# Four graph layers: the adjacency normalised once per group, one VectorE operation per hop, square sums by transposes, the message bias on VectorE

### What is the reference?

```python
# layer 0: the mean square of the hidden row, for an RMS norm
agg = epsilon * x + einsum('bnm,bmd->bnd', adjacency, x)
h = einsum('bnd,dh->bnh', agg, W1) + b1
h = silu(h * rsqrt(mean(square(h), axis=-1) + 1e-6) * rms_weight)
# layer 1: messages, weighted by exp(-distance) * adjacency, then a GRU
msg = relu(x @ w_msg.T + b_msg)
x_nmp = einsum('bnm,bmd->bnd', A, msg)
# layer 2: three hops with the row-normalised adjacency
adj_norm = adj / (adj.sum(axis=2, keepdims=True) + 1e-9)
curr = h_trans
out = conv_w[0] * curr
for k in range(1, 4):
    curr = einsum('bnm,bmo->bno', adj_norm, curr)
    out = out + conv_w[k] * curr
```

### What was edited?

The reciprocal row sums of a group are transposed and spread over all partitions (`spread_inverse`), and the adjacency is multiplied by them once (`normal_adjacency`). The hops use this product, so that VectorE has one operation over the whole group for each: a multiply-add by the constant `prop_k` for the first, a plain addition for the others. The small operation that scaled the reciprocals is gone. The column sums of the product tile are now four transposes a group and one reduction on VectorE. The matmul with the message bias is gone; VectorE adds the bias into the `msg` tile, and ScalarE applies the ReLU there in place. The orders of calls on all engines are different; of them two stretches are shown. The rest of the orders and the list of semaphores are left out.

```diff
@@ -186,8 +186,8 @@
         prop_sum, prop_mean = sb("prop_sum", [P, 1]), sb("prop_mean", [P, 1])
         code_w = sb("code_w", [P, 2, ROWS])
         gate_b, half_gate_b, half_bhn = sb("gate_b", [P, 2]), sb("half_gate_b", [P, 2]), sb("half_bhn", [P, 1])
-        row_sum, row_inv, row_inv3 = (sb(n, [P, GROUPS, G]) for n in ("row_sum", "row_inv", "row_inv3"))
-        ms, r_rms = sb("ms", [P, GROUPS, G]), sb("r_rms", [P, GROUPS, G])
+        row_sum, row_inv = (sb(n, [P, GROUPS, G]) for n in ("row_sum", "row_inv"))
+        ms, r_rms, square_sum = (sb(n, [P, GROUPS, G]) for n in ("ms", "r_rms", "square_sum"))
         hc_hi, hc_lo = (sb(n, [P, GROUPS, 2, G, PADDED + 2], F32R) for n in ("hc_hi", "hc_lo"))
         factor_points = sb("factor_points", [P, 2, GROUPS, 2, P])
         factor, points_lr = factor_points[:, 0], factor_points[:, 1]
@@ -204,6 +204,12 @@
         staging = factor_points[:].rearrange("p f k s n -> p (f k s) n")
         even_full, hh_full = staging[:, 0:EVEN_TAPS], staging[:, EVEN_TAPS:EVEN_TAPS + PRODUCTS - HH]
         conv1_full = staging[:, EVEN_TAPS + PRODUCTS - HH]
+
+        def normal_at(k):
+            return factor_points[:, :, k].rearrange("p f s n -> p f (s n)")
+
+        def in_halves(ap):
+            return ap.rearrange("p (f s) n -> p f (s n)", f=2)
         def column(name, k=0, n=1):
             first, count = FIRST_COL[name]
@@ -302,8 +308,7 @@
             def square_sums(k):
                 until(pe, "prod", k)
                 for g in range(G):
-                    last = pe.matmul(bank_a(k)[:, 0, g:g + 1], tile("agg", k)[:, g, :], ones[:, 0:1], start=True,
-                                     stop=True)
+                    last = pe.transpose(bank_a(k)[:, g, :], tile("agg", k)[:, g, :], ident[:])
                 last.then_inc(sem["sums"], 1)
@@ -370,10 +375,8 @@
                 until(pe, "hc", k)
                 until(pe, "hc_hi", k)
                 pe.wait_ge(set_dve, DVE_ROWS)
-                pe.matmul(bank_b(k), bias_rows[:], over_graphs(msg_b[:]), start=True, stop=False,
-                          skip_group_check=True)
                 for g in range(G):
-                    last = pe.matmul(bank_b(k)[:, g, :], tile("x1", k)[:, g, :], msg_w[:], start=False,
+                    last = pe.matmul(bank_b(k)[:, g, :], tile("x1", k)[:, g, :], msg_w[:], start=(g == 0),
                                      stop=(g == G - 1), skip_group_check=True)
                 last.then_inc(sem["msg_ps"], 1)
@@ -461,7 +464,15 @@
                               flat(tile("xc_lo", k)), False, True
                               ).then_inc(sem[("r_gate_ps", "z_gate_ps", "n_gate_ps")[gate]], 1)
+            def spread_inverse(k):
+                until(pe, "tz", k)
+                pe.wait_ge(sem["row_inv"], 2 * (k + 1))
+                for g in range(G):
+                    last = pe.transpose(bank_b(k)[:, g, :], row_inv[:, k, g:g + 1].to_broadcast([P, P]), ident[:])
+                last.then_inc(sem["inv_ps"], 1)
+
             def y1_t(k):
+                until(pe, "at_n", k)
                 until(pe, "y1", k)
                 for g in range(G):
                     last = pe.transpose(bank_b(k)[:, g, :], tile("tz", k)[:, g, :], ident[:])
@@ -478,7 +489,7 @@
                 until(pe, ("ht", "t2", "t1")[n - 1], k)
                 if n == 2:
                     until(pe, "x2_rows", k)
-                by_graph(pe, (bank_a, bank_b, bank_a)[n - 1](k), lambda g: tile("at", k)[:, g, :],
+                by_graph(pe, (bank_a, bank_b, bank_a)[n - 1](k), lambda g: factor_points[:, g // 2, k, g % 2],
                          lambda g: tile(("ht", "t2", "t1")[n - 1], k)[:, g, :]
                          ).then_inc(sem[("hop1_ps", "hop2_ps", "hop3_ps")[n - 1]], 1)
@@ -665,8 +677,8 @@
                 nc.scalar.activation(tile("edge", k), bank_a(k), ACT.Exp, scale=-1.0).then_inc(sem["edge"], 1)
             def message(k):
-                until(act, "msg_ps", k)
-                nc.scalar.activation(tile("msg", k), bank_b(k), ACT.Relu).then_inc(sem["msg"], 1)
+                until(act, "msg_sum", k)
+                nc.scalar.activation(tile("msg", k), tile("msg", k), ACT.Relu).then_inc(sem["msg"], 1)
             def nmp_high(k):
                 until(act, "nmp_ps", k)
@@ -833,7 +845,9 @@
             def mean_square(k):
                 until(dve, "sums", k)
-                V.tensor_scalar(ms[:, k], bank_a(k)[:, 0, 0:G], sum_b[:], RMS_EPS, ALU.add, ALU.max
+                V.tensor_reduce(square_sum[:, k], bank_a(k), AX_X, ALU.add).then_inc(sem["ms"], 1)
+                dve.wait_ge(sem["ms"], 2 * k + 1)
+                V.tensor_scalar(ms[:, k], square_sum[:, k], sum_b[:], RMS_EPS, ALU.add, ALU.max
                                 ).then_inc(sem["ms"], 1)
             def normalise(k, c):
@@ -945,6 +959,11 @@
                 V.tensor_tensor(tile("right_own", k), over_graphs(factor[:, k, 1, :]),
                                 column("own", 0, G).unsqueeze(2).to_broadcast([P, G, P]), ALU.mult
                                 ).then_inc(sem["right_own"], 1)
+
+            def message_sum(k):
+                until(dve, "msg_ps", k)
+                dve.wait_ge(late_in, 16 * LATE_LOADS)
+                V.tensor_tensor(tile("msg", k), bank_b(k), over_graphs(msg_row), ALU.add).then_inc(sem["msg_sum"], 1)
             def nmp_low(k):
                 until(dve, "xn_hi", k)
@@ -995,6 +1014,12 @@
                 until(dve, "y1_ps", k)
                 statistics(1, k, bank_b(k))
+            def normal_adjacency(k):
+                until(dve, "inv_ps", k)
+                dve.wait_ge(at_in[k], 16 * loads_of[k])
+                V.tensor_tensor(normal_at(k), in_halves(bank_b(k)), in_halves(tile("at", k)), ALU.mult
+                                ).then_inc(sem["at_n"], 1)
+
             def scaled_h(k):
                 until(dve, "in_ps", k)
                 until(dve, "r1", k)
@@ -1004,15 +1029,13 @@
             def hop(k, n):
                 until(dve, ("hop1_ps", "hop2_ps", "hop3_ps")[n - 1], k)
                 until(dve, ("w2h", "w1h", "w0h")[n - 1], k)
+                to, psum = tile(("t2", "t1", "prop")[n - 1], k), (bank_a, bank_b, bank_a)[n - 1](k)
                 if n == 1:
-                    until(dve, "row_inv3", k)
-                inverse = row_inv3 if n == 1 else row_inv
-                for g in range(G):
-                    last = V.scalar_tensor_tensor(
-                        out=tile(("t2", "t1", "prop")[n - 1], k)[:, g, :],
-                        in0=(bank_a, bank_b, bank_a)[n - 1](k)[:, g, :], scalar=inverse[:, k, g:g + 1],
-                        in1=tile(("w2h", "w1h", "w0h")[n - 1], k)[:, g, :], op0=ALU.mult, op1=ALU.add)
-                last.then_inc(sem[("t2", "t1", "prop")[n - 1]], 1)
+                    V.scalar_tensor_tensor(out=to, in0=psum, scalar=column("prop_k", 3), in1=tile("w2h", k),
+                                           op0=ALU.mult, op1=ALU.add).then_inc(sem["t2"], 1)
+                else:
+                    V.tensor_tensor(to, psum, tile(("w1h", "w0h")[n - 2], k), ALU.add
+                                    ).then_inc(sem[("t1", "prop")[n - 2]], 1)
             def leaky_relu(k):
                 until(dve, "prop", k)
@@ -1147,13 +1170,9 @@
             def row_inverse(k):
                 until(dve, "row_sum", k)
-                V.tensor_scalar(row_sum[:, k], row_sum[:, k], ROW_SUM_EPS, None, ALU.add).then_inc(sem["row_eps"], 1)
-                until(dve, "row_eps", k)
+                V.tensor_scalar(row_sum[:, k], row_sum[:, k], ROW_SUM_EPS, None, ALU.add).then_inc(sem["row_inv"], 1)
+                dve.wait_ge(sem["row_inv"], 2 * k + 1)
                 V.reciprocal(row_inv[:, k], row_sum[:, k]).then_inc(sem["row_inv"], 1)
-                until(dve, "row_inv", k)
-
-                V.tensor_scalar(row_inv3[:, k], row_inv[:, k], column("prop_k", 3), None, ALU.mult
-                                ).then_inc(sem["row_inv3"], 1)
             def set_gram(k):
                 dve.wait_ge(set_pe, PE_GRAM)
@@ -1238,7 +1259,7 @@
                 return Q.tensor_tensor(to, base, minus_half[:], ALU.pow)
             def rms(k):
-                until(pool, "ms", k)
+                pool.wait_ge(sem["ms"], 2 * (k + 1))
                 powers(ms[:, k], r_rms[:, k]).then_inc(sem["r_rms"], 1)
             def norm(k, n):
@@ (the order of calls on VectorE, first lines)
-            low(0); set_gram(0); set_gram_b(0); product(0); low(1); mean_square(0); set_prop(0); low(2)
-            set_prop_w(0); low(3); product(1); normalise(0, 0); mean_square(1); normalise(0, 1); set_bn(0)
-            product(2); normalise(0, 2); product(3); mean_square(2); set_conv1(0); normalise(0, 3); set_conv2(0)
+            low(0); set_gram(0); set_gram_b(0); product(0); low(1); set_prop(0); mean_square(0); low(2)
+            set_prop_w(0); set_bn(0); product(1); product(2); normalise(0, 0); low(3); mean_square(1)
```

(93 more changed lines are left out.)

43 lines of the change are left out of this document (11 added, 32 removed).

### What did one profiled run look like?

How to read it: one execution, slowest core, us unless ns; L and a number is a source line. 1 busy time by engine, 2 the same in 40 slices (tenths; PEclk the granted TensorE clock), 3 DMA queues, 4 the chain that set the end, 5 groups by cost and what they waited for, 6 DMA issues and landing times.

```text
span 171.9 us, 3419 instructions; the slowest of 8 cores (171.1 to 171.9 us)
## 1 busy us (share of the span) xinstructions
PE 165.3 (96%) x1207; PEld 151.4 (88%) x1207; DVE 124.5 (72%) x399; ACT 100.4 (58%) x209; POOL 74.5 (43%) x75
## 2 busy tenths in 40 slices
PE   7999999999999999999999999999999998899991
PEld 7999899789999999988979899988998798788781
DVE  0267599998762892652828964857899899999993
ACT  2055596899268556346865524393551695835482
POOL 0259560319406056071002261618593635657732
PEclk9999999999999999999999999999999999999999
DMA  5899902000001000000000000000000000000024
GB/s 139 227 301 314 307 26 67 0 0 2 0 4 61 0 4 0 0 2 4 0 0 4 0 0 0 6 0 0 2 6 0 0 0 0 4 0 2 0 102 146
DMA packets 4769, 7.42 MB, mean 43 GB/s; under 512 B 656, under 2 KB 2448, under 8 KB 4752
## 3 DMA queue, kind: packets, MB, share of 16 engines
q1 hardware_dynamic: 4320, 6.85, 12.8%
q10 hardware_dynamic: 432, 0.35, 0.9%
HBM read 6.15 MB, written 1.05 MB: 42 GB/s over the span
## 4 chain that ended last, share of the span: by engine, by line
PE 71%; DVE 11%; issue 6%; POOL 6%; ACT 3%; POOLq 1%; DVEq 0%
PE banks L215 13%; PE banks L216 13%; PE banks L217 13%; PE banks L329 8%; PE banks L221 8%; PE banks L554 3%; DVE stats L853 3%; PE banks L376 2%; PE banks L305 2%; PE banks L543 2%; POOL work L1281 2%; POOL work L1292 1%; POOL rstd L1238 1%; DVE mv L859 1%; PE banks L357 1%
## 5 line engine op out<-in xcount | busy, mean ns | idle before, releaser
L221 PE MATMUL banks<-work 128*128 128x128 f32 x192 | 25.6, 279 | 1.5 <-DVE work L1011 1.2
L221 PEld LDWEIGHTS banks<-work 128*128 128x128 f32 x192 | 23.5, 191 | 3.6 <-DVE work L1011 2.4
L1238 POOL TENSOR_TENSOR rstd<-ve,minus_half 128x4 f32<-128x4 f32 x15 | 17.1, 1140 | 20.9 <-DVE ve L863 20.6
L1011 DVE SCALAR_TENSOR_TENSOR work<-banks,row_inv,work 128x128 f32<-128x128 f32 x48 | 13.5, 342 | 3.5 <-PE banks L221 3.0
L329 PE MATMUL banks<-w,work 128*128 128x128 f32 x128 | 15.9, 276 | 0.0
L329 PEld LDWEIGHTS banks<-w,work 128*128 128x128 f32 x128 | 15.3, 192 | 0.6 <-issue 0.2
L226 ACT ACTIVATE halves<-banks 128x512 fp32r<-128x512 f32 x16 | 9.4, 595 | 10.8 <-PE banks L221 10.7
L215 PE MATMUL banks<-halves,wt_hi 128*128 128x512 f32 x36 | 14.9, 415 | 0.2 <-ACT work L688 0.2
L217 PE MATMUL banks<-halves,wt_lo 128*128 128x512 f32 x36 | 14.1, 393 | 0.0
L216 PE MATMUL banks<-halves,wt_hi 128*128 128x512 f32 x36 | 14.1, 392 | 0.0
L608 ACT ACTIVATE work<-work,cols_ident 128x512 f32<-128x512 f32 x16 | 10.7, 715 | 5.6 <-DVE work L842 5.6
(11 more groups left out here) (203 smaller groups left out, 485.6 us busy)
## 6 DMA issues: line engine op xcount, KB each, us to landing
work<-in_at SPq DMA_DIRECT2D x4, 256.0 KB, 6.5
ad<-in_ad SPq DMA_DIRECT2D x4, 256.0 KB, 5.8
work<-in_x SPq DMA_DIRECT2D x3, 256.0 KB, 7.4
out<-work SPq DMA_DIRECT2D x3, 256.0 KB, 2.6
factor_points<-in_even_taps SPq DMA_DIRECT2D x1, 576.0 KB, 8.4
work<-in_odd_taps SPq DMA_DIRECT2D x1, 512.0 KB, 10.3
work<-in_products_ih SPq DMA_DIRECT2D x1, 384.0 KB, 8.3
w<-in_w SPq DMA_DIRECT2D x1, 256.0 KB, 8.5
```

What stands on the lines that cost most here:

```text
L221: last = pe.matmul(psum[:, g, :], lhs(g), rhs(g), start=(g == 0), stop=(g == G - 1), skip_group_check=True)
L1011: last = V.scalar_tensor_tensor(out=tile(("t2", "t1", "prop")[n - 1], k)[:, g, :], in0=(bank_a, bank_b, bank_a)[n - 1](k)[:, g, :], scalar ...
L1238: return Q.tensor_tensor(to, base, minus_half[:], ALU.pow)
```

### How long did it take before?

| | before |
|---|---|
| time, median of 3 runs | 174.18 us (174.11 to 174.28) |
| profiled execution: its time, its span | 173.73 us, 171.9 us |
| spans of the 8 cores | 171.1 to 171.9 us |
| TensorE matmul (PE) | 165.3 us, 96% |
| TensorE weight load (PEld) | 151.4 us, 88% |
| VectorE (DVE) | 124.5 us, 72% |
| ScalarE (ACT) | 100.4 us, 58% |
| GpSimd (POOL) | 74.5 us, 43% |
| granted TensorE clock, mean of a core | 0.998 to 1.000 |
| chain that ended last | PE 71%, DVE 11%, issue 6%, POOL 6%, ACT 3% |

### What did the forecast say?

TensorE was taken to set the pace for most of the kernel, VectorE from 140 to 160 us. Terms -1.3 (TensorE work), -1.3 (hops at the end) and +1.1 (reductions) sum to -1.5 us: 172.7 us, range 170.8 to 174.7.

### Did it help?

The edit hardly moved the run time (+0.37%).

The changed kernel takes 174.88 us against 174.26 us before (medians of 8 runs each); the ratio is 1.0037, 95% interval 1.0025 to 1.0048. It is slower by 0.6 us, and a time of 172.7 us was forecast. One of the eight runs of the changed kernel took 189.46 us, with two cores at a mean granted clock of 0.84; like every run of this kind, it is left out of the ratio.

What follows compares the result with a forecast made beforehand.

Steps and rivals of the forecast that it cites:

- The work of TensorE: Whole kernel: fewer weight loads and no bias matmuls, against sixteen new transposes of the inverse; net -1.3 us.
- The prices on VectorE: Hop of four operations 1.13 us, one wide operation 0.68; twelve hops save 5.4, twelve new operations cost 8.2; 2.8 us busier.
- The reductions in the full stretch: Four reductions of 0.68 us, 2.7 us, from 20 to 40 us; set-up work can give way, so 1.1 us charged.
- TensorE saves 2.2 us by these transposes: Column sums: 4.0 us of weight loads replaced by sixteen transposes costing 1.8 us, so 2.2 us go.
- The hops at the end: 140 to 160 us: six wide hops of groups 2 and 3 save VectorE 2.7 us; half counted, -1.3 us.
- The strongest way to the other side: TensorE waits for all 2.7 us of reductions, end gain lost behind transposed inverse and adjacency product: 175.6 us; slower given 0.18.

### Why was the prediction wrong?

The forecast was 172.7 us, from three terms: 1.3 us less work for TensorE, 1.3 us won at the end by wide hops, and 1.1 us lost while VectorE is full early. Measured were 174.88 us against 174.26, slower by 0.6. The main cause is that the change moves work from TensorE to a VectorE that has no room for it before 50 us: with the four new reductions cut from 0.69 to 0.19 us, and nothing else altered, the kernel took 173.35 us, 1.5 us less and faster than before (ratio 0.9939). The second cause, 0.8 us, is at the end: GpSimd's bias additions, moved by the new order, hold up VectorE; with them cut short, and nothing else altered, the kernel took 174.11 us.

Two terms of the sum failed. The reductions were charged 1.1 us; 2.0 us less of them gave back 1.5 us, so that all 2.7 us cost about 2.1 us if the rest costs in proportion, an estimate. The end was to give 1.3 us and gave 0.1: 0.8 us were won and 0.7 us lost again. With these values the same sum is -1.2 + 2.1 - 0.1 = +0.8 us, near the measured +0.6. So both terms missed by about 1 us each.

- **The work of TensorE, forecast -1.3 us: right, as far as it can be read.** On the slowest cores its busy time fell from 165.3 to 164.1 us, by the medians of the eight cores from 165.0 to 164.4. The transposes load weights for 1.9 us where the column sums needed 4.0.
- **The prices on VectorE: right.** A hop takes 0.69 or 0.75 us instead of 1.13, a reduction 0.69, and VectorE is busy 2.6 us longer where 2.8 were forecast.
- **The reductions in the full stretch, charged 1.1 us: the right step, too small.** It was held that set-up work could give way to them. VectorE was busy 31.3 of the 38 us from 12 to 50 us before and 35.1 after, and 19.06 and then 19.57 of the 20 us from 20 to 40. TensorE's idle time there rose from at most 0.4 us to between 1.3 and 2.3 us, depending on the core. Not all of it is the reductions': 0.84 us on the slowest core is a wait for an input, and 0.5 to 0.65 us is a wait at 38 us that also stands with the reductions cut short, and in the kernel with the old operations in the new orders. It was a forecast of its own that TensorE saves 2.2 us by these transposes; with the column sums put back in the changed kernel TensorE had 2.0 us more to do and the time was 174.82 us, the same. So this part of the change is worth nothing: the work that it saves turns into waits for VectorE.
- **The hops at the end, forecast -1.3 us: the gain came in part and was given back.** From 120 to 160 us TensorE's idle time fell from 1.80 to 0.99 us, so 0.8 us were won. After that the last group's wide matmuls waited 1.33 us for VectorE, where an addition over 128x4 took 1.15 us instead of 0.17, ending with the additions of GpSimd beside it (162.38 and 162.35 us). With those cut short, 0.77 us came back. It is the new orders that bring this: with the old operations in the new orders the same addition took 1.14 us and the wait 1.3 us. The forecast priced VectorE's operations from their durations alone and left out that GpSimd's can lengthen them. The trace of the kernel before already showed it, VectorE and then GpSimd:

```profile
93.01 1.30 DVE L979 SCALAR_TENSOR_TENSOR work<-work 128x512 f32<-128x512 f32 x1
```

```profile
92.48 1.29 POOL L1276 TENSOR_TENSOR work<-work 128x512 f32<-128x512 f32 x1 [14.34 <-ACT work L700]
```

  The three other operations of that line took 0.69 us. This agrees with the Trainium skill, page "SBUF — State Buffer", section "Who interferes with whom": VectorE's second pair of ports is GpSimd's only one, and whoever takes it first keeps it for the whole instruction. The section names the form with a scalar among those that can take the pair, and operations with two inputs in SBUF as contending with GpSimd's reads; both kinds were seen to be held up, the leaky ReLU for 0.7 us in the kernel where the additions were moved. GpSimd's powers over 128x4 did not hold the small addition, though: it took 0.17 us at 161.03 us of the kernel before, inside powers that ran from 160.79 us. So the rule of the whole instruction fits the GpSimd operations over 128x512 here and not the powers.
- **The wide hops by themselves pay.** With the old hops in the changed kernel, orders unaltered, it took 177.44 us, 2.6 us more. That is against the new orders, which are made for them; against before it can't be read as a gain.
- **The strongest way to the other side, 175.6 us by waits for all four reductions and no gain at the end, was right in half of its mechanism.** The reductions did cost most of their 2.7 us, and the gain at the end was indeed lost, but to GpSimd, not to the transposed inverse and the adjacency product. These fall at 91 to 100 us and at 129 to 140 us, and TensorE is never idle from 88 to 141 us.
- **The orders.** The old operations in the new orders took 177.22 us, the new ones in the old orders, with the new calls put in by hand, 181.60, about 2 us of it by a lower clock on some cores. Neither half of the change can be priced without the other; the forecast said nothing on the orders but that set-up work could move.

The terms add up on the profiled cores: -1.2 of work, +2.25 of early idle time, -0.8 from 120 to 160 us and +0.7 behind it make +0.9 us, the difference of the spans (172.8 and 171.9). On another core with the span 172.8 us the same +0.9 is made up of -0.41, +1.41, -0.82 and +0.76, so single terms are known to about 0.8 us. Reductions and last additions cut together were not tried; if the two gains add, an estimate is 174.88 - 1.5 - 0.8 = 172.6 us.

What stays open: whether another order would find room for the reductions, and what the orders alone are worth to the new operations. Also not tried was the message bias on VectorE alone.

### What carries over to other kernels?

Where one engine is busy all the time and a second one is 95% busy beside it, work taken from the first and given to the second buys waits, not time: look at the second one's share in that stretch, not over the span (72% here). Before a gain is counted at the end of a kernel, look at what the third engine does at those moments: a tiny VectorE operation on the path can cost nearly as much as the GpSimd operation that it falls under (1.15 us under an addition of 1.25). And a move of such an operation must be read with the next one that it then falls on; shortening it tells more than moving it.

### What did the runs show of the hardware that was not expected?

- VectorE operations over 128x4 took 0.14 to 0.17 us, and 0.35 to 1.24 us when they fell under GpSimd operations over 128x512, by how late they came; they ended within 0.05 us of these. A leaky ReLU over 128x512, from SBUF to SBUF, took 1.41 instead of 0.69 us. Under GpSimd's powers over 128x4 the same small operation stayed at 0.17 us (before, at 161.03 us, in powers that ran from 160.79 us; after, at 60.05 us, in powers that ran from 59.29 us).
- In the kernel of before with the transposed square sums alone, a wait of 1.76 us at 31 us was followed on four cores of the profiled execution by a mean granted clock of 0.57 from 34 to 38 us, mostly the lower of the two levels (1.2 of 2.4 GHz), and those cores took 175.7 to 176.0 us. The other four had a wait for the same operation and kept the full clock there, and took 173.5 to 174.5 us. In this execution the four were those of one die; in three others the cores with spans of 175.3 to 176.0 us were one, six and three, on both dies in two of them, so the die does not decide it. What does stays open. The changed kernel, whose waits there are 0.65 us at the longest, kept the full clock.
